# Routed second layer: products of fp16 halves, with W2 addressed from TensorE's registers

### What is the reference?

```python
# x: (8, 256, 128) f32, so 2048 tokens of width 128
h = layernorm(x) * (1 + ca) + sa                  # modulation from silu(c) @ wmod
x = x + ga * ssm(h)                               # diagonal complex recurrence over 256 steps
h = layernorm(x) * (1 + cb) + sb
# mixture of experts on h, tokens xf (2048, 128); hidden 512; 2 shared experts, 8 routed, top 2
shared = mean_s(gelu(xf @ sW1[s] + sb1[s]) @ sW2[s] + sb2[s])
gates = xf @ rW + rb
topk_vals, topk_idx = top_k(gates, 2)
w = scatter of softmax(topk_vals) to (2048, 8)
y[e] = gelu(xf @ W1[e] + b1[e]) @ W2[e] + b2[e]   # W1[e]: 128x512, W2[e]: 512x128
x = x + gb * (shared + sum_e w[:, e] * y[e])
```

### Which lines change?

The first layer's weights are read from `w1hl` through a VectorE copy as before (now in a buffer of its own). For the second layer, ScalarE and VectorE make the fp16 halves of all eight W2 ahead of the loop. In the loop VectorE no longer copies W2 and the second bias; it splits the gelu's output into two fp16 halves, and TensorE takes three fp16 products for each 128 hidden columns in place of one fp32 product. TensorE loads the expert numbers into registers at each turn and addresses W2 and the bias by them. The factor 64 on W2 is taken out in the gate weights.

```diff
...
@@ -153,9 +153,11 @@
 
         yg = pq[:].rearrange("p s k t -> p (s k t)")[:, 0:UNROLL * D].rearrange("p (n d) -> p n d", n=UNROLL)
 
-        w1_now = gs[:].rearrange("p s k t -> p (s k t)").bitcast(F16).rearrange("p (n h) -> p n h", n=2)
-        w2_now = gd[:].rearrange("p s k t -> p s (k t)")
-        b1_now, b2_now = sb("b1_now", [P, UNROLL, HC]), sb("b2_now", [2, UNROLL, D], F16)
+        w2hl = sb("w2hl", [P, NE, 2 * H], F16)
+        hs_h = gs[:].rearrange("p s k t -> p (s k t)").bitcast(F16).rearrange("p (n h) -> p n h", n=UNROLL)
+        hs_l = gd[:].rearrange("p s k t -> p (s k t)").bitcast(F16).rearrange("p (n h) -> p n h", n=UNROLL)
+        w1_now = sb("w1_now", [P, 2, 2 * H], F16)
+        b1_now = sb("b1_now", [P, UNROLL, HC])
 
         back = w1_raw[:].rearrange("p e h -> p (e h)")[:, 0:NT * TOPK * D].rearrange("p (i k d) -> p i k d", i=NT, k=TOPK)
         mix = w2_raw[:, NS:, :].rearrange("p e h -> p (e h)")[:, 0:NT * D].rearrange("p (i d) -> p i d", i=NT)
...
@@ -517,6 +519,10 @@
                 act.wait_ge(s_w[NS + e], 32)
                 s.activation(w1hl[:, e, 0:H], w1_raw[:, NS + e, :], ACT.Copy, scale=WSCALE).then_inc(whi_done, 1)
 
+            def second_high(e):
+                act.wait_ge(s_w[NS + e], 32)
+                s.activation(w2hl[:, e, 0:H], w2_raw[:, NS + e, :], ACT.Copy, scale=WSCALE).then_inc(w2hi_done, 1)
+
             def gelu(u):
                 g, r = divmod(u, UNITS_G)
                 act.wait_ge(up_done, u + 1)
@@ -568,10 +574,14 @@
                     gelu(u)
                     if (j := job_behind(u, OUT_LAG)) is not None:
                         shared_out(j)
+            second_k = 0
             for u in range(FRONT_UNITS, BEFORE):
                 gelu(u)
                 if (j := job_behind(u, OUT_LAG)) is not None:
                     shared_out(j)
+                if second_k < NE:
+                    second_high(second_k)
+                    second_k += 1
             shared_out(len(JOBS) - 2)
 
 
@@ -581,7 +591,7 @@
                 act.wait_ge(r_up, t + (k + 1))
                 act.wait_ge(r_bias, t + (k + 1))
                 if from_tile(t, k, UNROLL):
-                    act.wait_ge(r_down, t + (k + 1 - UNROLL))
+                    act.wait_ge(r_split, t + (k + 1 - UNROLL))
                 for ch in range(HC):
                     last = s.activation(hs[:, n, ch * P:ch * P + P], routedU[n][:, ch * P:ch * P + P], ACT.Gelu,
                                         bias=b1_now[:, n, ch:ch + 1], scale=1.0 / WSCALE)
@@ -835,8 +845,9 @@
                 ts(tile_f[:, 0, :], tile_f[:, 0, :], float(NE - 1), None, ALU.min)
                 step(tt(tile_f[:, 1, :], tile_f[:, 1, :], cst[0:1, CONST["j128"]], ALU.add))
                 step(ts(tile_f[:, 1, :], tile_f[:, 1, :], float(NE * RG), None, ALU.min))
-                v.memset(expert_i[:, 0:ENTRIES + 2:ENTRIES + 1], 0)
-                v.tensor_copy(expert_i[:, 1:ENTRIES + 1], tile_f[:, 0, :])
+                v.memset(expert_i[:, 0:2], 0)
+                v.memset(expert_i[:, ENTRIES + 2:ENTRIES + 3], 0)
+                v.tensor_copy(expert_i[:, 2:ENTRIES + 2], tile_f[:, 0, :])
                 v.tensor_copy(tile_i[:], tile_f[:, 1, :]).then_inc(tiles_done, 1)
 
 
@@ -848,7 +859,7 @@
                 i4 = slice(QT * q, QT * q + QT)
                 first, second = (rows[:].bitcast(F32)[:, i4, k, WEIGHT] for k in range(TOPK))
                 dve.wait_ge(dif_exp, q + 1)
-                step(ts(wgt[:, 0, i4], wgt[:, 1, i4], 1.0, None, ALU.add))
+                step(ts(wgt[:, 0, i4], wgt[:, 1, i4], 1.0, WSCALE, ALU.add, ALU.mult))
                 step(v.reciprocal(first, wgt[:, 0, i4]))
                 tt(second, first, wgt[:, 1, i4], ALU.mult).then_inc(wgt_done, 1)
 
@@ -869,6 +880,11 @@
             def weights_low(e):
                 dve.wait_ge(whi_done, e + 1)
                 stt(w1hl[:, e, H:2 * H], w1_raw[:, NS + e, :], WSCALE, w1hl[:, e, 0:H], ALU.mult, ALU.subtract).then_inc(wlo_done, 1)
+
+
+            def second_low(e):
+                dve.wait_ge(w2hi_done, e + 1)
+                stt(w2hl[:, e, H:2 * H], w2_raw[:, NS + e, :], WSCALE, w2hl[:, e, 0:H], ALU.mult, ALU.subtract).then_inc(w2lo_done, 1)
 
 
             def small_halves():
@@ -923,14 +939,17 @@
             for e in range(NE // 2, NE):
                 weights_low(e)
             bias_halves()
-            for u in range(UNITS_G + BACK_LAG, BEFORE + 2):
+            for e in range(NE):
+                second_low(e)
+                if e == NE // 2:
+                    shared_base(1)
+            for u in range(2 * UNITS_G + BACK_LAG, BEFORE + 2):
                 if (j := job_behind(u, BACK_LAG)) is not None:
                     shared_base(j)
 
 
             dve.wait_ge(tiles_done, 1)
             dve.wait_ge(wlo_done, NE)
-            dve.wait_ge(b2_done, 1)
 
             def copy_turned(t, k):
                 n = k % UNROLL
@@ -950,12 +969,14 @@
                     dve.wait_ge(r_act, t + (k + 1 - UNROLL))
                 v.tensor_copy(b1_now[:, n, :], p_("b1")[:, bass.ds(e * HC + NS * HC, HC)]).then_inc(r_bias, 1)
 
-            def take_second(t, k, e):
+            def split_hidden(t, k):
                 n = k % UNROLL
-                if from_tile(t, k, 2):
-                    dve.wait_ge(r_down, t + (k - 1))
-                v.tensor_copy(b2_now[:, n, :], b2s[:, bass.ds(e * D, D)])
-                v.tensor_copy(w2_now[:, n % 2, :], w2_raw[:, bass.ds(e + NS, 1), :]).then_inc(r_second, 1)
+                dve.wait_ge(r_act, t + (k + 1))
+                if from_tile(t, k, UNROLL):
+                    dve.wait_ge(r_down, t + (k + 1 - UNROLL))
+                v.tensor_copy(hs_h[:, n, :], hs[:, n, :]).then_inc(r_high, 1)
+                dve.wait_ge(r_high, t + (k + 1))
+                tt(hs_l[:, n, :], hs[:, n, :], hs_h[:, n, :], ALU.subtract).then_inc(r_split, 1)
 
             def routed(t, k, experts):
 
@@ -965,10 +986,10 @@
                 if isinstance(t, int) and t + k == 0:
                     shared_base(len(JOBS) - 2)
                 if inside(t, k - 1):
-                    take_second(t, k - 1, experts[k])
+                    split_hidden(t, k - 1)
 
             def experts_from(t):
-                return load(mybir.EngineType.DVE, expert_i[0:1, bass.ds(t, UNROLL + 2)], UNROLL + 2, NE - 1)
+                return load(mybir.EngineType.DVE, expert_i[0:1, bass.ds(t + 1, UNROLL + 2)], UNROLL + 2, NE - 1)
 
             take_first(0, 0, experts_from(0)[1])
             copy_turned(0, 0)
@@ -1181,31 +1202,41 @@
                     last = mm(o, low, xgT[:, n, 0, :], start=False, stop=True)
                 last.then_inc(r_up, 1)
 
-            def second_layer(t, k):
+            def second_layer(t, k, e):
                 n = k % UNROLL
-                pe.wait_ge(r_act, t + (k + 1))
-                pe.wait_ge(r_second, t + (k + 1))
+                pe.wait_ge(r_split, t + (k + 1))
                 if from_tile(t, k, 2):
                     pe.wait_ge(r_y, t + (k - 1))
                 o = routedY[n % 2][:, 0:D]
-                mm(o, unscale16[:], b2_now[:, n, :], start=True, stop=False)
+                mm(o, ones16[0:2, :], b2s[:, bass.ds(e * D, D)], start=True, stop=False)
                 for ch in range(HC):
                     c128 = slice(ch * P, ch * P + P)
-                    last = mm(o, hs[:, n, c128], w2_now[:, n % 2, c128], start=False, stop=ch == HC - 1)
+                    high, low = w2_all[:, bass.ds(e * (2 * H) + ch * P, P)], w2_all[:, bass.ds(e * (2 * H) + (H + ch * P), P)]
+                    mm(o, hs_h[:, n, c128], high, start=False, stop=False)
+                    mm(o, hs_h[:, n, c128], low, start=False, stop=False)
+                    last = mm(o, hs_l[:, n, c128], high, start=False, stop=ch == HC - 1)
                 last.then_inc(r_down, 1)
 
-            def routed(t, k, _):
+            def routed(t, k, experts):
 
                 if inside(t, k + 1):
                     turn_rows(t, k + 1)
                 if inside(t, k):
                     first_layer(t, k)
                 if inside(t, k - 2):
-                    second_layer(t, k - 2)
+                    second_layer(t, k - 2, experts[k])
+
+            w2_all = w2hl[:].rearrange("p e h -> p (e h)")
+
+            def experts_from(t):
+                return load(mybir.EngineType.PE, expert_i[0:1, bass.ds(t, UNROLL + 2)], UNROLL + 2, NE - 1)
 
             turn_rows(0, 0)
             shared_back(len(JOBS) - 2)
-            tile_steps(pe, routed)
+            pe.wait_ge(tiles_done, 1)
+            pe.wait_ge(w2lo_done, NE)
+            pe.wait_ge(b2_done, 1)
+            tile_steps(pe, routed, experts_from)
 
 
             pe.wait_ge(r_act, TILES)
...
```

(10 more changed lines are left out.)

### Where does the old version spend its time?

The page is one execution under the profiler, slowest core; times in us unless marked ns, Lnnn a source line. Parts: engine busy times, 40 slices in busy tenths (PEclk is TensorE's granted clock), DMA queues, the critical chain, the costliest instruction groups (busy, mean ns, idle before and its releaser), DMA issues.

```text
span 219.0 us, 5102 instructions
## 1 busy us (share of the span) xinstructions
PE 168.0 (77%) x1347; PEld 122.7 (56%) x1347; DVE 146.1 (67%) x603; ACT 112.5 (51%) x297; POOL 124.4 (57%) x169
## 2 busy tenths in 40 slices
PE   0542736677589999999408999999999999998700
PEld 0211634554254555444208999999999999984300
DVE  2999999999985635994306765666666667530392
ACT  2280533567335643545102777777777777765200
POOL 3435268665568867787730266566556556664250
PEclk9999995589979999999955999999999999999965
DMA  6939990010022210123113222222222222000863
GB/s 198 348 95 290 371 366 31 24 30 24 1 63 73 73 50 27 49 64 108 61 40 69 51 70 62 60 68 60 60 72 48 63 61 60 26 26 12 279 196 96
DMA packets 22409, 20.97 MB, mean 96 GB/s; under 512 B 3039, under 2 KB 17635, under 8 KB 22395
## 3 DMA queue, kind: packets, MB, share of 16 engines
q1 hardware_dynamic: 19680, 15.81, 23.8%
q0 software_dynamic: 2272, 4.24, 5.9%
q10 hardware_dynamic: 442, 0.76, 1.0%
HBM read 13.85 MB, written 6.35 MB: 92 GB/s over the span
## 4 chain that ended last, share of the span: by engine, by line
PE 42%; POOL 21%; issue 13%; DVE 13%; DMA 7%; SPq 1%; ACT 0%; DVEq 0%; POOLq 0%
POOL expert_rows L404 12%; PE psY L1194 10%; PE psG L1194 9%; POOL gd L369 3%; DMA w_raw<-expert_results 3%; PE psU L1181 2%; PE psU L1179 2%; PE psU L1180 2%; PE psY L1091 2%; POOL rstd L375 2%; POOL rows L380 2%; DVE stats L650 1%; PE psY L1191 1%; PE psG L1191 1%; DMA fst<-in_first 1%
## 5 line engine op out<-in xcount | busy, mean ns | idle before, releaser
L457 POOL DMA_INDIRECT expert_results<-pq,to_row x39 | 39.5, 1014 | 34.3 <-DVE tags L942 13.8
L404 POOL DMA_INDIRECT expert_rows<-rows,pos x32 | 34.4, 1074 | 10.5 <-issue 8.5
L525 ACT ACTIVATE hs<-psU,par 128x512 f32<-128x512 f32 x32 | 21.8, 687 | 22.8 <-PE psU L1079 22.8
L586 ACT ACTIVATE hs<-psU,b_now 128x128 f32<-128x128 f32 x80 | 22.8, 368 | 16.4 <-PE psU L1181 16.4
L948 DVE COPY gs<-w1hl 128x1024 f16 x39 | 17.6, 450 | 9.9 <-issue 9.9
L1194 PE MATMUL psY<-gd,hs 128*128 128x128 f32 x160 | 23.2, 288 | 0.0
L1091 PE MATMUL psY<-hs,w_raw 128*128 128x512 f32 x42 | 22.0, 614 | 0.0
L1194 PE MATMUL psG<-gd,hs 128*128 128x128 f32 x152 | 22.0, 288 | 0.0
L1194 PEld LDWEIGHTS psY<-gd,hs 128*128 128x128 f32 x160 | 19.4, 191 | 1.3
L1194 PEld LDWEIGHTS psG<-gd,hs 128*128 128x128 f32 x152 | 18.4, 191 | 1.3
L940 DVE COPY xgT<-psT 128x256 f16<-128x256 f16 x20 | 5.8, 291 | 17.8 <-PE psT L1165 17.8
(11 more groups left out here) (210 smaller groups left out, 464.9 us busy)
## 6 DMA issues: line engine op xcount, KB each, us to landing
w_raw<-in_w SPq DMA_DIRECT2D x20, 256.0 KB, 6.8
xg<-expert_rows SPq DMA_DIRECT2D x39, 65.0 KB, 1.8
mtab<-modulation SPq DMA_DIRECT2D x8, 256.0 KB, 5.8
x_sb<-in_x SPq DMA_DIRECT2D x4, 256.0 KB, 5.5
rows<-rows SPq DMA_DIRECT2D x8, 128.0 KB, 2.2
w_raw<-expert_results SPq DMA_DIRECT2D x4, 256.0 KB, 4.9
w_raw<-expert_results SPq DMA_DIRECT2D x2, 512.0 KB, 5.2
expert_results<-pq,to_row POOLq DMA_INDIRECT x39, 2.2
```

Source lines behind the costliest of these rows:

```text
L404: g.indirect_dma_start(rows_dram, bass.IndirectOffsetOnAxis(ap=pos[:, n:n + 1], axis=0), rows[:, i, k, :], None).then_inc(s_sent, 16)
L457: g.indirect_dma_start(back_dram, bass.IndirectOffsetOnAxis(ap=to_row[:, n:n + 1], axis=0), yg[:, n, :], None, bounds_check=T * TOPK - 1, ...
L525: s.activation(hs[:, u % 4, :], sharedU[u % 2][:], ACT.Gelu, bias=p_("b1")[:, r:r + 1], scale=1.0 / WSCALE).then_inc(act_done, 1)
L586: last = s.activation(hs[:, n, ch * P:ch * P + P], routedU[n][:, ch * P:ch * P + P], ACT.Gelu, bias=b1_now[:, n, ch:ch + 1], scale=1.0 / W ...
```

### How fast was the old version?

| what | value |
|---|---|
| median of three runs | 222.45 us |
| the profiled execution: its span | 219.0 us |
| TensorE (PE) busy | 168.0 us, 77% |
| VectorE (DVE) busy | 146.1 us, 67% |
| ScalarE (ACT) busy | 112.5 us, 51% |
| GpSimd (POOL) busy | 124.4 us, 57% |
| chain that ended last | PE 42%, POOL 21%, issue 13%, DVE 13%, DMA 7% |

### What happened to the run time?

Slower: a run takes 3.7% more time than it did.

The changed kernel took 229.63 us (median of 4, 228.67 to 230.06) against 222.29 us on the same chip: a ratio of 1.037, 95% interval 1.032 to 1.041. It is 7.3 us slower. The profiled execution has a span of 228.1 us, 9.1 us above the one of before; the difference is larger than that of the medians, since the execution of the kernel before that was profiled was one of its shorter ones (a span lies 1.9 us under the time of its execution here, 228.1 against 229.98, and that of before is 219.0).

A forecast was written before the change was run, and what follows sets the result against it. It took VectorE to become the bound, at 8.2 to 8.8 us a turn against 8.1: +1 to +7 us over some 9.5 turns, plus perhaps 0.5 us for TensorE's first table load. Forecast 227 us, between 218 and 237.

The forecast's parts named there:

- slower by over 2%: Whole kernel: the changed kernel's time rises by more than 2%; chance 0.53.
- The share that it gave to the loop: Loop over 39 routed tiles: +1 to +7 us over some 9.5 turns.
- its price for TensorE's registers: Loop, TensorE: loading six register values lifts a turn from 6.4 to about 7.4 us, plus address arithmetic for nine registers a tile.
- Twelve fp16 products take 0.67 us in place of 1.09, which is worth some 16 us over the loop: Second layer on TensorE: a turn of four tiles takes 6.4 us in place of 8.1, alone giving 16 us.
- If TensorE stalls alike when it loads the expert numbers, a turn costs it about 7.4 us, and VectorE becomes the bound: Loop, TensorE: a stall like VectorE's 1.02 us gives about 7.4 us a turn, address arithmetic on top; VectorE bounds.
- VectorE's turn is 8.2 to 8.8 us: Loop, VectorE: 7.2 to 7.8 us of work plus the 1.02 us load, against 8.1 us a turn.
- The added work ahead of the loop costs about nothing, since both engines wait for GpSimd's scatter: Ahead of the loop: added casts and subtractions for W2 fall in waits for GpSimd's scatter, costing about nothing.
- The first table load of TensorE: TensorE's first load of expert numbers: perhaps 0.5 us.

### Why was the prediction right, and which of its steps were not?

**The direction and the size: right.** It gave 227 us, between 218 and 237, and slower by over 2% as the likeliest case. The kernel took 229.63 us in place of 222.29. The share that it gave to the loop also came out: +1 to +7 us were summed, and from the first transpose to GpSimd's last scatter the profiled executions differ by 5.2 us. But it left out the late start, 3.2 us more, and its price for TensorE's registers was too low without any effect on the time, since VectorE's turn was longer still. That second point is luck.

**The main cause.** Two costs each hold a turn of four routed tiles above the old 8.10 us, and either alone is enough to lose what the fp16 products save. One is TensorE's load of the expert numbers with the register addresses that hang on it; the other is VectorE's split of the gelu's output into two fp16 halves (a cast and a subtraction for each tile), with its own load. The changed kernel's turn was 8.58 us in the mean. With VectorE's split taken out, a turn still takes 8.4 us and the kernel 226.77 us; with TensorE's registers taken out, it still takes 8.7 us and the kernel 229.54 us; with both out a turn takes 6.86 us and the kernel 213.15 us. A third cost is separate: the subtractions that make the low halves of W2 ahead of the loop hold up a GpSimd scatter for 3 us (4.01 in place of 1.00), and without them the kernel took 226.62 us.

**"Twelve fp16 products take 0.67 us in place of 1.09, which is worth some 16 us over the loop": the mechanism right, the size too large.** The best turn is 6.86 us and not 6.4: the twelve products stand for 0.78 us behind the bias product, since the first of them comes 0.1 us later than the others follow each other. Against 8.10 us that is 1.24 us a turn, or 11 to 12 us over the loop in place of 16.

**"If TensorE stalls alike when it loads the expert numbers, a turn costs it about 7.4 us, and VectorE becomes the bound": half wrong.** This is the term that was mis-sized. TensorE's turn with the load, and with VectorE's split out of the way, measured 8.4 us; with fixed addresses as well it measured 6.86. The table load and the register addresses cost it 1.5 us a turn, more than the 1.24 us that the products save. The pause in the profile shows about 1.0 to 1.1 us of it, and most of the rest lies in the first tiles of a turn: in the kernel without the split the first two tiles of a turn took 1.92 and 1.86 us, the third 1.71. VectorE does set the turn, but only 0.2 us above what TensorE needs by itself, so relieving it alone shortens a turn by no more than that.

**"VectorE's turn is 8.2 to 8.8 us": right.** It was 8.58 us in the mean, and 8.7 us with TensorE relieved. Its work, 7.11 us, is just under what was summed (7.2 to 7.8), as the ends of its operations overlap: the subtraction of 0.69 us that starts at 142.94 us is followed by the next copy 0.61 us later; its pause for the load is longer than the 1.02 us taken from the kernel before, namely 1.38, and 1.48 with fixed addresses on TensorE. A reading of the timelines that no run isolates: from the start of a turn's last operation to the first of the next turn 2.07 us pass (144.78 to 146.85, a subtraction that waits for VectorE's own cast), and 2.11 us (146.16 to 148.27) with split and TensorE's load both out, where VectorE had waited before its last operations. Before it was 1.44 us (155.34 to 156.78), behind copies that had no wait between them. It may be that the load takes some 2.1 us from the last issue, and that after a wait less of it is hidden behind work already issued; this is not shown.

**"The added work ahead of the loop costs about nothing, since both engines wait for GpSimd's scatter": wrong.** This term was put at nothing and measured about 3 us. VectorE had time there, but the engine that it waited for was not left alone. One scatter took 4.01 us in place of 1.00 while five of the subtractions ran, the first transpose of the loop came 3.2 us later, and leaving the subtractions out gave back 3.0 us. With all eight moved some 9 us later and nothing left out, the scatter that met them took 1.38 us and the kernel 227.95 us. The forecast lay 2.6 us under the result, about the size of this omission. The first table load of TensorE, put at perhaps 0.5 us, cost about 0.3: the second transpose followed the first by 1.30 us, and by 1.04 before and with fixed addresses.

The Trainium skill, "SBUF — State Buffer", section "Who interferes with whom", says that VectorE and GpSimd share one pair of SBUF ports as an exclusive lock. VectorE takes the pair in its 2-port modes, which `tensor_scalar` can enter, and with two SBUF inputs it contends with a GpSimd instruction that reads SBUF. The trace fits both: a scatter, which takes its row numbers from SBUF, lasted 2.60 us beside a row of one-input `tensor_scalar` operations of about 0.35 us each, and 4.01 us beside two-input subtractions of 0.61 us each. By the page the engine that issues first keeps the pair for its whole instruction; here the scatter stayed held over a row of five and ended 0.83 us after it. The page also reports that `tensor_tensor` did not stall a DMA and infers that descriptor generation needs the write side. Whether the scatter was stopped in making its descriptors or in reading the row numbers, no run here separates.

**What stays open.** Which scatter is held. A row of eight subtractions placed 9 us later held one scatter by 0.4 us only; a row of three in the changed kernel met scatters that took 1.08 and 0.96 us. In the held cases the row and the scatter began within 0.1 us of each other, the row first in one and the scatter first in others, but in the row of eight the distance was 0.14 us, so that is not enough for a rule. How the 1.5 us a turn on TensorE divide between the loads and the register arithmetic was not separated either. And no run kept all the work and met both limits at once: the kernel of 213.15 us leaves the split out and reads one expert's W2 for every tile, so it shows what the two costs are worth and not a time that a kernel with all its work has reached.

### What carries over to other kernels?

When two engines are each close to the bound, take both out in one experiment before you judge either: here each edit alone changed a turn by 0.2 us or less, and both together by 1.7 us. A matmul addressed by registers saves the copy but is not free: price the load of its table and the addresses per turn of the loop, on the engine that is the bound, and compare them with what is saved. And work put where its engine is idle isn't free if that engine shares something with the one that everybody waits for: look at the durations of the other engine's instructions there, not only at the idle time.

### What was not expected of the hardware?

A GpSimd scatter that normally takes 0.96 us took 4.01 us beside a row of VectorE operations of 3.08 us, ending 0.83 us after the row; beside a row of 1.75 us it took 2.60 us, ending 0.84 us after it. The kernel before has such a case too, 3.21 us beside a row of 2.48 us that makes the low halves of W1:

```profile
...
94.35 3.21 POOL L404 DMA_INDIRECT expert_rows<-rows,pos  x1 [0.30 <-issue]
...
94.25 2.48 DVE L871 SCALAR_TENSOR_TENSOR w1hl<-w_raw,w1hl 128x512 f16<-128x512 f32 x4
...
```

In the loop the scatter of results had a mean of 1.01 us before and 1.21 us in the changed kernel. With the split on VectorE taken out it was 0.98 us, but with the split in place and fixed addresses on TensorE it was 1.07 us, so the split alone does not set it.
